# Attention with another order and PSUM plan, experts with sixteen three-pass down products and the ratio row by DMA

## The chip, the cores and the metric

The kernel runs on one core of one Trainium2 chip. The metric is the device time of one execution, in microseconds. Five engines work side by side, each with its own queue of instructions: TensorE (PE; its weight loads are PEld), VectorE (DVE), ScalarE (ACT), GpSimd (POOL) and SyncE (SP), which issues the DMAs here. They wait for one another through semaphores. TensorE writes into PSUM, which has eight banks of 512 fp32 columns on 128 partitions; GpSimd works on SBUF alone.

## What is computed

Eight sequences of 512 tokens, width 128, pass a token tower, four layers of causal linear attention with a feed-forward, and a gated layer of eight experts. All is fp32. Cut to what matters here:

```python
for i in range(DEPTH):                       # 4 layers, 8 heads of 16, buckets of 64 tokens
    h = layer_norm(x, ln1_g[i], ln1_b[i])
    q, k, v = (split(h @ wq[i]), split(h @ wk[i]), split(h @ wv[i]))
    # q: softmax over 16, k: exp; context and key sums of the buckets before (cumulative sums)
    att = causal_linear_attn(q, k, v)
    x = x + (att @ wo[i] + bo[i])
    h = layer_norm(x, ln2_g[i], ln2_b[i])
    x = x + (gelu(h @ w1[i] + b1[i]) @ w2[i] + b2[i])

top_p, _ = top_k(softmax(x @ Wg), 2)         # experts: all 8 for both of the two weights
top_p = top_p / sum(top_p)
for i in range(2):
    h = gelu(einsum('btd,edf->ebtf', x * top_p[..., i:i+1], W1) + b1)
    out = out + einsum('ebtf,efd->btd', h, W2) + sum(b2)
```

## The kernel before, in words

**Work and order.** Every engine's program is written out by hand, with `Fori` loops over pairs of sequences (4), layers (the first and last unrolled, two in a loop) and the batches of the experts (8, first and last unrolled). The two sequences of a pair are its halves, s = 0 and 1. Nothing but the order in each program and the semaphores sets the order of the work.

**Attention of a layer** (`layer_phases` in each engine's part). The first pair's front is done alone; then the loop `Fori(1, PAIRS)` runs three iterations, each with the front of one pair (transposes of the normalised input, L1421 to L1424; queries, L1362; keys and values, L1371; contexts of the buckets, L1381; transposes of the queries, L1394) and the back of the pair before (products of queries and contexts, L1399; transposes of the result, L1410; output product, L1413). VectorE takes the queries' maximum, masks the contexts (`masked`), divides (`attended`), and adds the residual (`attn_residual`), with the statistics of the next norm (`x_stats`). ScalarE copies the transposed tiles (`transposed`), takes the exponentials of queries and keys, copies v (`keys_values`) and normalises the next pair (`prepare_next`). GpSimd makes the cumulative sums over the buckets (`contexts`, L455, six additions of 0.47 us for a half) and the small chain of the norm's rstd (`back_rstd`), and adds the row bo. A last piece after the loop finishes the back of the last pair and goes over to the feed-forward.

**Banks.** Transposes and the output product of half s go through bank s (TB). Queries have banks 2 and 7 (QB), keys and values 3 and 4 (KVB), contexts 5, 6 and 7 (GB). The products of queries and contexts use banks 3 and 4 too, which is why TensorE waits for v of half 0 ahead of those of half 1:

```python
keys_values(0)
pe.wait_ge(v_ready[0], a + 1)
products(pair - 1, 1)
output(pair - 1, 0)
```

**Experts.** A batch is 32 units u (8 experts x 4 blocks of 128 hidden columns). TensorE's step u makes the up product of unit u + 3 in three passes of reduced-precision operands (hi x hi, lo x hi, hi x lo; L1505 to L1507) and a down product. VectorE multiplies the up product by the ratio row `rb` (L988), since the second weight is the first times a ratio of its token; ScalarE takes both gelus (L1212, L1213); VectorE adds them into one of four buffers `hid` (L1007). The down product of a unit is either whole (fp32, L1542) or three-pass (L1520 to L1522). The list `SPLIT` names the three-pass units: 12 of 32. For these GpSimd makes two parts, hi (L557) and lo (L560), into one of two buffers, and TensorE uses them `SPLIT_LAG` = 2 steps later. VectorE writes a `hid` buffer again only when GpSimd has split what was in it. During a batch the gate of the next batch is worked out at the steps named in `AT` and `GATE_AT`. In step 21 `input_transposes` transposes the next input and makes the ratio row with four outer products of `ratio` and the identity (L1497); ScalarE copies the row out of PSUM into `rb` (L1202).

## Time and profile before

| | |
|---|---|
| median of 3 runs | 1130.97 us (1130.14 to 1131.99) |
| the profiled execution | 1131.04 us, of which the span from the first to the last instruction 1128.9 us |
| mean granted TensorE clock | 0.989 of 2.4 GHz |
| TensorE matmuls busy | 1047.8 us, 93% of the span |
| VectorE busy | 822.6 us, 73% |
| ScalarE busy | 721.2 us, 64% |
| GpSimd busy | 653.5 us, 58% |
| an attention loop iteration (queries of one to queries of the next) | 16.4 us |
| a batch of the experts (steady) | 51.4 us |

Busy shares are means over stages with different limits, and a matmul's end is modelled, so TensorE's 93% does not tell where it waits. How long a piece of TensorE's work takes is read best from the starts of its weight loads: from one group's start to the next.

### The profile page before, as it was taken

How to read it: one execution, taken by the hardware profiler on the slowest of the kernel's cores; microseconds unless marked ns; L12 is line 12 of the kernel's file. 1: busy time of each engine (PE TensorE's matmuls, PEld its weight loads, DVE VectorE, ACT ScalarE, POOL GpSimd, SP SyncE). 2: the span in 40 equal slices, each digit the busy share in tenths (PEclk: the TensorE clock that was granted, in tenths of full speed). 3: DMA queues.
4: the chain of work that ended last, by engine and by line, in shares of the span. 5: the costliest groups of instructions: out<-in, count | busy, mean ns of one | idle time of the engine just before them, and what ended most of it. 6: DMA issues, size and time to landing. Idle time of an engine off the chain costs nothing.

```text
span 1128.9 us, 19391 instructions
## 1 busy us (share of the span) xinstructions
PE 1047.8 (93%) x5408; PEld 750.6 (66%) x5408; DVE 822.6 (73%) x2388; ACT 721.2 (64%) x1280; POOL 653.5 (58%) x976
## 2 busy tenths in 40 slices
PE   5999887788999899898999899899999999999998
PEld 2766655676667766776667766576766667676765
DVE  3777789767557765677557753688888988888886
ACT  2333556465565555765566555688878888888886
POOL 7732267876238642666238631476766766676755
PEclk9999999799999999999999999899999999999999
DMA  5100000000000010000000000000000000000000
GB/s 172 36 1 0 1 1 20 1 0 13 26 20 1 0 38 1 19 0 12 26 19 1 1 1 0 1 1 10 1 9 0 9 0 9 9 0 9 0 10 10
DMA packets 9323, 13.69 MB, mean 12 GB/s; under 512 B 1344, under 2 KB 6848, under 8 KB 9152
## 3 DMA queue, kind: packets, MB, share of 16 engines
q1 hardware_dynamic: 8256, 11.08, 3.2%
q0 software_dynamic: 1024, 2.10, 0.7%
q8 instruction: 19, 0.31, 0.1%
q14 instruction: 24, 0.20, 0.1%
HBM read 11.08 MB, written 2.10 MB: 12 GB/s over the span
## 4 chain that ended last, share of the span: by engine, by line
PE 54%; POOL 20%; issue 15%; DVE 8%; POOLq 1%; ACT 1%; DMA 0%; DVEq 0%
PE ps L1542 12%; POOL cm L455 8%; PE ps L1325 5%; PE ps L1505 5%; PE ps L1506 5%; PE ps L1507 5%; POOL rstd L317 4%; PE ps L259 3%; POOL x L327 3%; PE ps L1522 2%; PE ps L1520 2%; PE ps L1521 2%; PE ps L1295 2%; PE ps L1297 2%; PE ps L1296 2%
## 5 line engine op out<-in xcount | busy, mean ns | idle before, releaser
L1212 ACT ACTIVATE ps<-ps,c_moe 128x512 f32<-128x512 f32 x256 | 169.2, 661 | 63.5 <-DVE hT L988 61.7
L988 DVE TENSOR_TENSOR hT<-ps,rb 128x512 f32<-128x512 f32 x256 | 175.3, 685 | 36.9 <-PE ps L1507 33.2
L1213 ACT ACTIVATE pr<-hT,c_moe 128x512 f32<-128x512 f32 x256 | 182.9, 714 | 0.0
L1325 PE MATMUL ps<-g,w_f 128*128 128x512 f32 x320 | 164.3, 595 | 0.0
L1505 PE MATMUL ps<-x_hi,w_up_hi 128*128 (+1 forms) x256 | 159.1, 622 | 1.6 <-issue 1.6
L1097 ACT ACTIVATE g<-ps,w_f 128x512 f32<-128x512 f32 x160 | 108.2, 688 | 63.3 <-PE ps L1297 63.0
L455 POOL TENSOR_TENSOR cm<-cm 128x136 f32<-128x136 f32 x192 | 90.6, 472 | 56.2 <-DVE cm L853 43.6
L315 POOL TENSOR_TENSOR st_nmean<-st_mv,minus_t 128x4 f32<-128x4 f32 x80 | 16.0, 200 | 179.8 <-DVE st_mv L615 179.8
L1295 PE MATMUL ps<-x_hi,w_hi 128*128 128x512 f32 x160 | 102.4, 640 | 8.5 <-DVE x_lo L634 8.2
L1506 PE MATMUL ps<-x_lo,w_up_hi 128*128 (+1 forms) x256 | 101.6, 397 | 0.0
L1507 PE MATMUL ps<-x_hi,w_up_lo 128*128 (+1 forms) x256 | 101.5, 396 | 0.0
L800 DVE TENSOR_TENSOR x<-ps,x 128x512 f32 (+1 forms) x64 | 44.0, 687 | 74.4 <-PE ps L259 52.1
L1007 DVE TENSOR_TENSOR qT<-ps,pr 128x512 f32<-128x512 f32 x128 | 87.9, 687 | 9.1 <-ACT pr L1213 7.0
L1007 DVE TENSOR_TENSOR kT<-ps,pr 128x512 f32<-128x512 f32 x128 | 87.9, 687 | 8.9 <-ACT pr L1213 7.5
L557 POOL TENSOR_TENSOR hid_hi<-kT,one_t 128x512 fp32r<-128x512 f32 x56 | 58.3, 1040 | 62.0 <-DVE kT L1007 62.0
L1542 PE MATMUL ps<-qT,w_down 128*128 128x512 f32 x176 | 90.1, 593 | 0.0
L557 POOL TENSOR_TENSOR hid_hi<-qT,one_t 128x512 fp32r<-128x512 f32 x40 | 41.6, 1040 | 58.2 <-DVE qT L1007 58.2
L1542 PE MATMUL ps<-kT,w_down 128*128 128x512 f32 x144 | 74.2, 597 | 1.1 <-ACT yT L1206 1.0
L560 POOL TENSOR_TENSOR hid_lo<-kT,hid_hi 128x512 fp32r<-128x512 f32 x56 | 72.4, 1293 | 4.4
L1505 PEld LDWEIGHTS ps<-x_hi,w_up_hi 128*128 128x128 f32 x256 | 48.9, 191 | 38.8 <-issue 34.5
L1506 PEld LDWEIGHTS ps<-x_lo,w_up_hi 128*128 128x128 f32 x256 | 49.1, 192 | 36.8 <-issue 32.5
L259 PEld LDWEIGHTS ps<-con,n 128*128 128x128 f32 x352 | 42.1, 143 | 44.8 <-issue 40.6
(154 smaller groups left out, 2541.2 us busy)
## 6 DMA issues: line engine op xcount, KB each, us to landing
w_f<-ffn_w SPq DMA_DIRECT2D x5, 515.5 KB, 3.3
w_up<-moe_up SPq DMA_DIRECT2D x4, 512.0 KB, 3.7
out<-h_tok SPq DMA_DIRECT2D x8, 256.0 KB, 2.3
w_down<-moe_down SPq DMA_DIRECT2D x1, 1280.0 KB, 11.2
w_la<-attn_w SPq DMA_DIRECT2D x4, 257.0 KB, 2.7
w_dn<-moe_dn SPq DMA_DIRECT2D x4, 192.0 KB, 4.0
x<-emb,idx POOLq DMA_INDIRECT x32, 2.6
pos_sb<-pos SPq DMA_DIRECT2D x1, 256.0 KB, 2.6
```

Source lines behind the costliest of these rows:

```text
L455: ins = pool.tensor_tensor(cm[s][:, u, 0:CW], cm[s][:, u - 1, 0:CW], cm[s][:, u, 0:CW], ALU.add)
L988: dve.tensor_tensor(z2[u % 2][:, :], bank(MZB[u % 4]), rb[:, turn(b)], ALU.mult).then_inc(mz2_ready, 1)
L1007: dve.tensor_tensor(hid[u % 4][:, :], bank(MZB[u % 4]), g2[u % 2][:, :], ALU.add).then_inc(mh_ready, 1)
L1097: act.activation(g[u % 4][:, :], bank(ZB[u % 4]), ACT.Gelu, bias=w_f[:, c:c + 1]).then_inc(g_ready, 1)
L1212: act.activation(bank(MZB[u % 4]), bank(MZB[u % 4]), ACT.Gelu, bias=b1)
L1213: act.activation(g2[u % 2][:, :], z2[u % 2][:, :], ACT.Gelu, bias=b1).then_inc(mg_ready, 1)
L1295: pe.matmul(dst, w1_hi[:, w], h_hi[s], start=True, stop=False)
L1325: ins = pe.matmul(bank(YB[s]), w_f[:, FF + j * P:FF + (j + 1) * P], g[u % 4][:, :], start=(j == 0), stop=(j == J - 1))
L1505: pe.matmul(dst, w_up_hi[:, w], x1_hi[:, turn(b)], start=True, stop=False)
L1506: pe.matmul(dst, w_up_hi[:, w], x1_lo[:, turn(b)], start=False, stop=False)
L1507: pe.matmul(dst, w_up_lo[:, w], x1_hi[:, turn(b)], start=False, stop=True).then_inc(mz_ps, 1)
L1542: ins = pe.matmul(bank(MYB), w_down[:, w:w + P], hid[u % 4][:, :], start=(u == 0), stop=(u == E * J - 1))
```

## The change

Attention: the products of queries and contexts get banks of their own (`OB`: 3 and 4 for half 0, 5 and 6 for half 1), the output product goes to bank 2 (`WOB`) inside the loop, and the order changes on four engines; VectorE divides a half in one instruction in place of two (L867), and the residual reads the bank it is given. Experts: 16 units are three-pass, in an explicit list; five of them (`ACT_HI`) have their hi part made by ScalarE; the buffers of the parts are four (`RING`), and TensorE uses them three steps later. The ratio row of batches 1 to 7 is written to memory by SyncE and read back onto all partitions, and `GATE_AT` moves GpSimd's input product from unit 17 to 18. The step counter of the gate's statistics (`gst_seen`) becomes a step of another counter, with the same wait. The diff, cut to what matters:

```diff
 AT = dict(result_T=3, result=6, stats=2, gate_T=8, transposed=11, logits=12, top=15, share=18, input_T=21,
-          input_hi=24, ratios=25, input_lo=26)
-GATE_AT = dict(norm=1, ratio=15, input=17)
-
-
-
-SPLIT = [u for u in range(E * J) if u % 2 and u not in (3, 5, 19, E * J - 1)]
+          input_hi=24, input_lo=26)
+GATE_AT = dict(norm=1, ratio=15, input=18)
+
+
+
+SPLIT = [1, 7, 9, 10, 12, 13, 15, 18, 19, 21, 22, 23, 24, 26, 27, 28]
 WHOLE = [u for u in range(E * J) if u not in SPLIT]
-SPLIT_LAG = 2
+ACT_HI = [10, 13, 19, 24, 28]
+SPLIT_LAG = 3
+RING = 4
 DN_COLS = -(-len(SPLIT) // LAYERS) * P
...
         QB, KVB, GB = [2, 7], [3, 4], [5, 6, 7]
-        LAST_OB = [3, 5]
+        OB, WOB = [3, 5], 2
         FIRST_NB = [2, 7]
...
             sp.dma_start(w_f[:, :], ffn_w[LAYERS]).then_inc(d_f, 16)
-            with sp.Fori(0, B) as b:
+
+            def ratio_row(b, first=False):
+
+                sp.wait_ge(gden_ready, b + 1)
+                sp.dma_start(ratio_rows.rearrange("(t p) -> p t", p=P), ratio[:, :],
+                             allow_slow_non_contiguous=True).then_inc(rb_row, 16)
+                sp.wait_ge(rb_row, b * 16)
+                if not first:
+                    sp.wait_ge(mz2_ready, (b - 1) * (E * J))
+                sp.dma_start(rb[:, turn(b)], ratio_rows.partition_broadcast(P)).then_inc(rb_ready, 16)
+                sp.wait_ge(rb_ready, b * 16)
+
+            def store(b):
                 sp.wait_ge(out_ready, b + 1)
...
                              h_tok[:, bass.ds(b * T, T), :]).then_inc(d_out, 16)
+
+            ratio_row(1, True)
+            for b in range(B - 2):
+                store(b)
+                ratio_row(b + 2)
+            store(B - 2)
+            store(B - 1)
             sp.wait_ge(d_out, 16 * B)
...
                         contexts(pair, front, s)
+                    for s in range(2):
                         back_rstd(pair - 1, back, s)
...
-            def gate_ratio(stp, b):
+            def gate_ratio(stp, b, later=True):
                 pool.wait_ge(gap_ready, b + 1)
+                if later:
+                    pool.wait_ge(rb_row, (b - 1) * 16)
                 stp.done(pool.tensor_tensor(ratio[:, :], e_t[:, :], gap[:, :], ALU.pow))
...
-                at = b * len(SPLIT) + i
-                pool.wait_ge(mh_ready, b * (E * J) + (SPLIT[i] + 1))
+                u = SPLIT[i]
+                src = hid[u % 4][:, :]
                 if wait_used:
-                    pool.wait_ge(hid_used, at - 1)
-                src = hid[SPLIT[i] % 4][:, :]
-                pool.tensor_tensor(hid_hi[HB[i]][:, :], src, one_t[:, 0:1].broadcast_to([P, S]), ALU.mult
-                                   ).then_inc(hid_hi_ready, 1)
-                pool.wait_ge(hid_hi_ready, at + 1)
+                    pool.wait_ge(hid_used, b * len(SPLIT) + (i - RING + 1))
+                if u in ACT_HI:
+                    pool.wait_ge(act_hi_ready, b * len(ACT_HI) + (ACT_HI.index(u) + 1))
+                else:
+                    own = len(SPLIT) - len(ACT_HI)
+                    pool.wait_ge(mh_ready, b * (E * J) + (u + 1))
+                    pool.tensor_tensor(hid_hi[HB[i]][:, :], src, one_t[:, 0:1].broadcast_to([P, S]), ALU.mult
+                                       ).then_inc(hid_hi_ready, 1)
+                    pool.wait_ge(hid_hi_ready, b * own + (i + 1 - sum(a < u for a in ACT_HI)))
                 pool.tensor_tensor(hid_lo[HB[i]][:, :], src, hid_hi[HB[i]][:, :].bitcast(F32), ALU.subtract
...
                     attended(pair - 1, back, 1)
-                    for s in range(2):
-                        attn_residual(pair - 1, back, s)
-                        masked(pair, s)
-                        x_stats(back, s, pair - 1, k_of(pair - 1))
+                    attn_residual(pair - 1, back, 0, WOB)
+                    masked(pair, 0)
+                    x_stats(back, 0, pair - 1, k_of(pair - 1))
+                    masked(pair, 1)
+                    attn_residual(pair - 1, back, 1, WOB)
+                    x_stats(back, 1, pair - 1, k_of(pair - 1))
                     front.close()
...
                 for s in range(2):
-                    attended(PAIRS - 1, stp, s, LAST_OB[s])
+                    attended(PAIRS - 1, stp, s)
                     ff_split(0, s)
                 for s in range(2):
-                    attn_residual(PAIRS - 1, stp, s)
+                    attn_residual(PAIRS - 1, stp, s, TB[s])
                     x_stats(stp, s, PAIRS - 1, k_of(PAIRS - 1))
...
                         affine(w_la, 4 * P, k_of(pair), s, TB[s])
+                    exp_queries(pair, 0)
                     transposed(pair - 1, 0, aT_ps, aT, aT_ready)
-                    exp_queries(pair, 0)
+                    exp_queries(pair, 1)
                     keys_values(pair, 0)
-                    exp_queries(pair, 1)
                     prepare_next(pair, 0)
+                    keys_values(pair, 1)
+                    transposed(pair - 1, 1, aT_ps, aT, aT_ready)
                     transposed(pair, 0, qT_ps, qT, qT_ready)
-                    transposed(pair - 1, 1, aT_ps, aT, aT_ready)
-                    keys_values(pair, 1)
                     prepare_next(pair, 1)
...
             def ratios(b):
-                act.activation(rb[:, turn(b)], bank(GLB), ACT.Copy).then_inc(rb_ready, 1)
+                act.activation(rb[:, turn(b)], bank(GLB), ACT.Copy).then_inc(rb_first, 1)
...
                 act.activation(yT[0][:, :], bank(MYB), ACT.Identity, bias=b2_twice[:, 0:1]).then_inc(myT_ready, 1)
+
+            def round_hidden(b, u, first):
+                i = SPLIT.index(u)
+                act.wait_ge(mh_ready, b * (E * J) + (u + 1))
+                if i >= RING or not first:
+                    act.wait_ge(hid_used, b * len(SPLIT) + (i - RING + 1))
+                act.activation(hid_hi[HB[i]][:, :], hid[u % 4][:, :], ACT.Copy).then_inc(act_hi_ready, 1)
...
                     act.activation(g2[u % 2][:, :], z2[u % 2][:, :], ACT.Gelu, bias=b1).then_inc(mg_ready, 1)
+                    if u - 1 in ACT_HI:
+                        round_hidden(b, u - 1, first)
                     if u == 1 and not first:
...
                     pe.wait_ge(hT_ready[s], k_of(pair) + 1)
+                    if s == 0 and later:
+                        pe.wait_ge(t_free[1], k_of(pair))
                     if s == 1 and later:
...
-                def contexts(pair, s):
+                def contexts(pair, s, later=False):
...
                         pe.wait_ge(qs_ready[1], layer * PAIRS + pair + 1)
+                        if later:
+                            pe.wait_ge(att_ready[1], layer * PAIRS + pair)
                     else:
...
                     pe.wait_ge(eq_ready[s], layer * PAIRS + pair + 1)
-                    pe.wait_ge(t_free[s], k_of(pair) + 1)
                     transposes(pe, TB[s], lambda t: eq[s][:, t * P:(t + 1) * P]).then_inc(qT_ps[s], 1)
-                def products(pair, s, at=KVB[0]):
+                def products(pair, s):
...
                         ctx_u = zero_ctx[:, :] if u == 0 else cm[s][:, u - 1, :]
-                        ins = pe.matmul(bank(at + t // 2)[r:r + BUCKET, (t % 2) * OW:(t % 2 + 1) * OW],
+                        c = (t % 2) * 2 * P
+                        ins = pe.matmul(bank(OB[s] + t // 2)[r:r + BUCKET, c:c + OW],
                                         qT[s][:, u * BUCKET:(u + 1) * BUCKET], ctx_u, start=True, stop=True)
...
-                def output(pair, s):
+                def output(pair, s, dst):
                     pe.wait_ge(aT_ready[s], layer * PAIRS + pair + 1)
                     for t in range(T):
-                        ins = pe.matmul(bank(TB[s])[:, t * P:(t + 1) * P], aT[s][:, t * P:(t + 1) * P],
+                        ins = pe.matmul(bank(dst)[:, t * P:(t + 1) * P], aT[s][:, t * P:(t + 1) * P],
                                         w_la[:, 3 * P:4 * P], start=True, stop=True)
...
                     contexts(0, s)
+                    pe.wait_ge(t_free[s], k_of(0) + 1)
                     query_transposes(0, s)
...
                     queries(pair, 1, True)
+                    products(pair - 1, 1)
                     pe.wait_ge(att_ready[0], a)
...
                     keys_values(0)
-                    pe.wait_ge(v_ready[0], a + 1)
-                    products(pair - 1, 1)
-                    output(pair - 1, 0)
-                    contexts(pair, 0)
+                    pe.wait_ge(qs_ready[0], a + 1)
+                    output(pair - 1, 0, WOB)
+                    contexts(pair, 0, True)
+                    keys_values(1)
+                    attended_transposes(1)
                     query_transposes(pair, 0)
-                    pe.wait_ge(att_ready[1], a)
-                    attended_transposes(1)
-                    keys_values(1)
-                    output(pair - 1, 1)
                     contexts(pair, 1)
+                    pe.wait_ge(t_free[0], k_of(pair) + 1)
+                    output(pair - 1, 1, WOB)
                     query_transposes(pair, 1)
...
                 pe.wait_ge(n_ready[0], k + 1)
+                pe.wait_ge(t_free[1], k)
                 transposes(pe, FIRST_NB[0], lambda t: n[0][:, t, :]).then_inc(nT_ps[0], 1)
...
                 for s in range(2):
-                    products(PAIRS - 1, s, LAST_OB[s])
+                    products(PAIRS - 1, s)
                 for s in range(2):
...
-            def input_transposes(b):
+            def input_transposes(b, first=False):
                 pe.wait_ge(xs_ready, b + 1)
-                transposes(pe, GTB, lambda t: xs[:, t, :])
-                for t in range(T):
-                    ins = pe.matmul(bank(GLB)[:, t * P:(t + 1) * P], ratio[:, t:t + 1].broadcast_to([P, P]), ident,
-                                    start=True, stop=True)
+                ins = transposes(pe, GTB, lambda t: xs[:, t, :])
+                if first:
+                    for t in range(T):
+                        ins = pe.matmul(bank(GLB)[:, t * P:(t + 1) * P], ratio[:, t:t + 1].broadcast_to([P, P]), ident,
+                                        start=True, stop=True)
                 ins.then_inc(xs_ps, 1)
...
```

TensorE in the attention loop, from the queries of half 1 to the contexts of half 0, before (nrm is the divided result, kT its transpose, yT the exponential of the keys, v the values):

```order
L1368 MATMUL ps<-w_la,hT 128x128 [waits cm_ready_1,hT_ready_1]
L1368 MATMUL ps<-w_la,hT 128x128 x3
L259 MATMUL ps<-con,nrm 128x128 [waits att_ready_0]
L259 MATMUL ps<-con,nrm 128x128 x3
L1375 MATMUL ps<-w_la,hT 128x256 x4
L1447 REGISTER_ALU
L1406 MATMUL ps<-zero_ctx,qT 64x144 [waits ctx_ready_1,qT_ready_1,v_ready_0]
L1406 MATMUL ps<-cm,qT 64x144 x7
L1416 MATMUL ps<-w_la,kT 128x128 [waits aT_ready_0]
L1416 MATMUL ps<-w_la,kT 128x128 x3
L1390 MATMUL ps<-v,yT 128x136 [waits qs_ready_1,v_ready_0]
L1390 MATMUL ps<-v,yT 128x136 x6
```

Here the products of half 1 stand behind the keys and wait for v. TensorE at the same place of the changed program:

```order
L1407 MATMUL ps<-w_la,hT 128x128 [waits cm_ready_1,hT_ready_1]
L1407 MATMUL ps<-w_la,hT 128x128 x3
L1447 MATMUL ps<-zero_ctx,qT 64x144 [waits ctx_ready_1,qT_ready_1]
L1447 MATMUL ps<-cm,qT 64x144 x7
L263 MATMUL ps<-con,nrm 128x128 [waits att_ready_0]
L263 MATMUL ps<-con,nrm 128x128 x3
L1414 MATMUL ps<-w_la,hT 128x256 x4
L1490 REGISTER_ALU
L1457 MATMUL ps<-w_la,kT 128x128 [waits aT_ready_0,qs_ready_0]
L1457 MATMUL ps<-w_la,kT 128x128 x3
L1431 MATMUL ps<-v,yT 128x136 [waits att_ready_1,qs_ready_1,v_ready_0]
L1431 MATMUL ps<-v,yT 128x136 x6
```

The products of half 1 stand right behind the queries without a wait for v, the output product and the contexts of half 0 follow the keys, and the contexts now wait for the divided result of half 1.

TensorE in the experts' steady loop, around the input transposes, before:

```order
L1505 MATMUL ps<-x_hi,w_up_hi 128x512
L1506 MATMUL ps<-x_lo,w_up_hi 128x512
L1507 MATMUL ps<-x_hi,w_up_lo 128x512
L259 MATMUL ps<-con,nrm 128x128 [waits xs_ready]
L259 MATMUL ps<-con,nrm 128x128 x3
L1497 MATMUL ps<-con,ratio 128x128 x4
L1528 REGISTER_ALU
L1505 MATMUL ps<-x_hi,w_up_hi 128x512 [waits mh_ready]
L1506 MATMUL ps<-x_lo,w_up_hi 128x512
L1507 MATMUL ps<-x_hi,w_up_lo 128x512
```

The outer products of the ratio follow the transposes, and the next up product follows them. TensorE at the same place of the changed program:

```order
L1563 REGISTER_ALU
L1564 MATMUL ps<-hid_hi,w_dn_hi 128x512 [waits hid_split]
L1565 MATMUL ps<-hid_lo,w_dn_hi 128x512
L1566 MATMUL ps<-hid_hi,w_dn_lo 128x512
L263 MATMUL ps<-con,nrm 128x128 [waits xs_ready]
L263 MATMUL ps<-con,nrm 128x128 x3
L1572 REGISTER_ALU
L1549 MATMUL ps<-x_hi,w_up_hi 128x512 [waits mh_ready]
L1550 MATMUL ps<-x_lo,w_up_hi 128x512
L1551 MATMUL ps<-x_hi,w_up_lo 128x512
L1563 REGISTER_ALU
L1564 MATMUL ps<-hid_hi,w_dn_hi 128x512 [waits hid_split]
```

The four outer products of the ratio are gone, and a three-pass product stands ahead of the transposes and another behind the next up product.

## Rows read from the trace of the kernel before

Times are us from the span's start. The stretch from 355.9 us is the attention loop's second iteration in layer 1, the one from 870 us a steady batch of the experts.

**Rows 1.** Two stretches: length; PE, PEld, DVE, ACT, POOL busy; clock, DMA, GB/s.

```profile
355.90:372.30 16.40, 15.35 (x134) 13.08 (x133) 11.80 (x44) 10.44 (x24) 11.57 (x24) 1.00 0.00 0
...
870.00:921.40 51.40, 51.23 (x202) 35.29 (x201) 44.59 (x84) 42.50 (x69) 35.05 (x34) 1.00 0.02 5
```

**Rows 2.** Timeline of the attention iteration: TensorE's weight loads (start, length, idle before).

```profile
358.35 1.60 PEld L1375 LDWEIGHTS ps<-w_la,hT 128*128 128x128 f32 x8
...
361.10 0.13 PEld L1406 LDWEIGHTS ps<-zero_ctx,qT 128*64 128x64 f32 x1 [1.15 <-ACT v L1142]
...
362.23 0.97 PEld L1416 LDWEIGHTS ps<-w_la,kT 128*128 128x128 f32 x8 [0.20 <-issue]
...
363.32 0.99 PEld L1390 LDWEIGHTS ps<-v,yT 64*128 64x128 f32 x14
...
364.78 0.42 PEld L259 LDWEIGHTS ps<-con,pr 128*128 128x128 f32 x4 [0.47 <-issue]
...
365.60 1.60 PEld L1375 LDWEIGHTS ps<-w_la,hT 128*128 128x128 f32 x8
```

**Rows 3.** The same stretch: ScalarE's second half of keys and values.

```profile
360.39 0.38 ACT L1141 ACTIVATE yT<-ps 128x256 f32<-128x256 f32 x1
...
360.67 0.38 ACT L1142 ACTIVATE v<-ps 128x256 f32<-128x256 f32 x1
```

**Rows 4.** Timelines of a layer's first iteration: GpSimd's sum, then TensorE's weight loads.

```profile
339.43 3.22 POOL L455 TENSOR_TENSOR cm<-cm 128x136 f32<-128x136 f32 x6
...
341.48 0.47 PEld L259 LDWEIGHTS ps<-con,nrm 128*128 128x128 f32 x4
...
346.89 0.99 PEld L1390 LDWEIGHTS ps<-v,yT 64*128 64x128 f32 x14
```

**Rows 5.** Timeline of layer 0, second iteration: TensorE's first products.

```profile
227.92 0.13 PEld L1406 LDWEIGHTS ps<-zero_ctx,qT 128*64 128x64 f32 x1 [1.48 <-issue]
```

**Rows 6.** Timeline of an expert batch: TensorE's weight loads.

```profile
906.12 0.97 PEld L1497 LDWEIGHTS ps<-con,ratio 128*128 128x128 f32 x8
907.01 0.19 PEld L1505 LDWEIGHTS ps<-x_hi,w_up_hi 128*128 128x128 f32 x1
...
907.58 0.42 PEld L1542 LDWEIGHTS ps<-qT,w_down 128*128 128x128 f32 x2
908.24 0.19 PEld L1505 LDWEIGHTS ps<-x_hi,w_up_hi 128*128 128x128 f32 x1 [0.24 <-issue]
...
909.14 0.19 PEld L1520 LDWEIGHTS ps<-hid_hi,w_dn_hi 128*128 128x128 f32 x1
...
909.84 0.19 PEld L1505 LDWEIGHTS ps<-x_hi,w_up_hi 128*128 128x128 f32 x1
...
910.54 0.42 PEld L1542 LDWEIGHTS ps<-kT,w_down 128*128 128x128 f32 x2
```

**Rows 7.** The same batch: GpSimd.

```profile
898.58 1.04 POOL L557 TENSOR_TENSOR hid_hi<-kT,one_t 128x512 fp32r<-128x512 f32 x1 [0.20 <-DVE kT L1007]
899.70 1.29 POOL L560 TENSOR_TENSOR hid_lo<-kT,hid_hi 128x512 fp32r<-128x512 f32 x1
900.95 1.04 POOL L545 TENSOR_TENSOR nrm<-n,p 128x512 f32<-128x512 f32 x1
```

**Rows 8.** The same batch: ScalarE, one unit and the next.

```profile
899.72 0.71 ACT L1213 ACTIVATE pr<-hT,c_moe 128x512 f32<-128x512 f32 x1
...
900.98 0.71 ACT L1213 ACTIVATE pr<-hT,c_moe 128x512 f32<-128x512 f32 x1
```

**Rows 9.** The same batch: GpSimd's end of the ratio, VectorE's first product of the next batch.

```profile
898.19 0.20 POOL L541 TENSOR_TENSOR gden<-ratio,one_t 128x4 f32<-128x4 f32 x1
...
918.50 0.69 DVE L988 TENSOR_TENSOR hT<-ps,rb 128x512 f32<-128x512 f32 x1 [0.17 <-PE ps L1507]
```

**Rows 10.** DMA issues: line or tiles, queue, count, KB each, us to landing.

```profile
x<-emb,idx POOLq DMA_INDIRECT x32, 2.6
...
rows<-tok_rows SPq DMA_DIRECT2D x1, 192.0 KB, 3.1
```

70 lines of the change are left out of this document (34 added, 36 removed).

## Prediction

> **What bounds the kernel now.** I read the table of stretches first, then TensorE's weight-load queue row by row in one attention iteration and one expert batch, and only then the other engines beside it. In those stretches [rows 1] TensorE is busy 15.35 of 16.40 us and 51.23 of 51.40 us; VectorE, ScalarE and GpSimd have over 4 us free in each, and the granted clock is 1.00 (2.4 GHz). The loops run 4 layers x 3 such iterations and 8 such batches, so most of the time is TensorE's work or a wait of TensorE.
>
> In the attention iteration two waits stand out [rows 2]. The products of half 1 (L1406, zero_ctx) start at 361.10, 1.15 us after the key and value weights end (358.35 + 1.60), released by ScalarE's copy of v. The query transposes at 364.78 come 0.47 us after the group before them, where a plain wait on a semaphore costs 0.20, as at 362.23. Without these (1.12 and 0.27 us) the iteration would be 15.0 us. The expert batch has no such hole; there only less work on TensorE helps.
>
> **Attention, part by part.** Today the products of half 1 write banks 3 and 4, which hold the new keys and values, so they wait until ScalarE has read them. ScalarE's second exponential starts at 360.39 and the last copy of v ends at 360.67 + 0.38 = 361.05 [rows 3]: from the last key weights to v ready it is 1.10 us. The change puts those products into banks 5 and 6 and ahead of the keys, where TensorE needs nothing of ScalarE's, and lays the output product of half 0 (362.23 to 363.32, 1.09 us [rows 2]) behind the keys. So 1.09 us of work covers 1.10 us of read-out, and about 0.05 us of wait is left before the contexts of half 0. The output product goes to bank 2, so the query transposes no longer wait for the residual: 0.27 us gone too. What is late next: behind the second keys TensorE now has two groups of transposes (0.82 us from 364.78 to 365.60 [rows 2]) before the contexts of half 1, which need v of half 1, 1.10 us after those keys. That is a new wait of about 0.3 us. New iteration: 15.0 + 0.05 + 0.3 = 15.4 us, **1.0 us less**.
>
> The other moved waits. With the output in bank 2 the next queries wait for the residual of half 1. VectorE now masks half 1 before that residual instead of after it; the queries stand behind two groups of transposes and the products, so it has over 2 us: covered. On GpSimd the two cumulative sums (3.22 us each [rows 4]) run back to back now, and the two rstd chains follow; nothing in the loop waits for those before the next iteration's statistics. At the end of a layer the transposes into bank 2 wait for that residual, where they waited for the mask; one follows the other at once, so I take nothing, between minus and plus 0.5 us a layer.
>
> First iteration of a layer: here the products of half 1 now stand too early. GpSimd ends their sum at 339.43 + 3.22 = 342.65, and TensorE would be there at 341.48 [rows 4]: a new wait of 1.2 us, with the transposes (0.44), keys (1.63) and the output product queued behind it. From 342.70, adding 1.13 for the products and 0.44, 1.63 and 1.10, the contexts start at 347.0; they start at 346.89 now [rows 4]. So this iteration gains nothing and loses about 0.15. In layer 0 the next iteration's first products wait 1.48 us for GpSimd anyway [rows 5], which swallows a loss of that size.
>
> Attention: 4 layers x 2 iterations x 1.0 - 3 x 0.15 = **7.5 us less**.
>
> **Experts, part by part.** A whole (fp32) down product takes 0.66 us until the next weights and makes the up product behind it 0.90 us instead of 0.70: 0.86 together. A three-pass one takes 0.70 [rows 6]. Four more of them: 4 x 0.16 = 0.64 us a batch, over 8 batches 5.1. The ratio's four outer products take 906.12 to 907.01 [rows 6], 0.89 us, and leave seven batches: 6.2. ScalarE's copy of that row goes too, off the path.
>
> What is added. On GpSimd a rounding pair takes 1.12 + 1.25 = 2.37 us from start to start, a low part alone 1.25 [rows 7]. Eleven pairs and five low parts are 32.3 us where twelve pairs were 28.4: its 35.05 us a batch [rows 1] become 39 of 50, on average covered. Locally it is tight: units 21, 22, 23, 24, 26 and 27 are five pairs and one low part, 13.1 us, from about 0.5 us after step 21 begins. TensorE uses the low part of 27 in step 30. Its steps between (0.70 for an up, 0.70 for a three-pass, 0.86 for a whole product, 0.4 for the four input transposes, half of the 0.82 in [rows 2]; the 0.89 above is gone) begin 13.4 us after step 21 and its up product comes first: 14.1. So GpSimd has about 0.4 us to spare, and I count no wait for it.
>
> ScalarE is the nearer limit. It takes 1.26 us a unit where it runs without a gap [rows 8]. TensorE's steps 22 to 28, mostly three-pass, are now 9.3 us; ScalarE has seven units, 8.8, and two copies (x_hi, and the rounding of unit 24) that I take as half a unit each: 10.1. The lead of three units absorbs part of the 0.8; the rest is a wait where step 29 needs unit 28. Bounds: nothing and 0.8. I take 0.35, a little under the middle because of the lead. 8 x 0.35 = 2.8 us given back.
>
> The ratio row: SyncE now writes 512 ratios to memory and reads them back onto 128 partitions. The ratio is done at 898.4 and the first product that uses it starts at 918.50 [rows 9]: 20.1 us of cover. No row shows such a transfer. From below it costs what a gather of 128 rows does, 2.6 us, from above, for 512 pieces, four times that, 10.4; a broadcast of 192 KB took 3.1 [rows 10]. So 5.7 to 13.5 us, hidden at both ends. On SyncE's queue the output store stands behind it, and waits for a later event in any case. I count nothing.
>
> The Trainium skill's page "DMA: Bandwidth & Descriptors" (section "Rules for kernel authors") speaks against this transfer: a last dimension that is not contiguous lowers to one descriptor per element and should be rearranged. By that rule the row is slow, and the sum is the same as long as it stays under the cover.
>
> The renamed step counter of the norm costs nothing: the same instructions with the same wait.
>
> Experts: 5.1 + 6.2 - 2.8 = **8.5 us less**. Both: 16.0. The profiled execution took 1131.04 us (span 1128.9 and 2.1 around it), 0.07 above the median of the three runs: 1131.0 - 16.0 = **1115 us**.
>
> **Rivals.** About 0.2%, 2.3 us, is what a measurement of this kernel can tell from no change.
> (a) The attention order only moves the wait, and the contexts of half 0 or half 1 wait a whole read-out. For: v still comes 1.10 us after the keys in both halves. Against: the work that now stands between. Experts alone: 1131.0 - 8.5 = 1122.5.
> (b) More comes free: both attention waits go whole in eight iterations (8 x 1.4 - 0.5 = 10.7) and the experts wait for nothing (11.3): 1109.
> (c) GpSimd becomes the bound of the last third of a batch. A late low part of unit u also holds VectorE's sum of unit u + 4, which has its buffer, and that holds TensorE's up products, so lateness feeds itself. For: 0.4 us to spare over eleven instructions. Against: their times are steady. Each us beyond the spare costs 8; from 2.0 us a batch the kernel is slower than before, and at 2.6 it takes 1136.
> (d) The ratio row comes after its 20.1 us. One us late costs 7; a row of 24 us gives 1115 + 27 = 1142. This is what the page's rule would do if each piece cost twice what a gathered row costs. Against: the 13.5 above.
> (e) The parts cancel, or the instructions do not move as the code says: 1131. Against: the order as built shows both moves.
>
> **Numbers.** Forecast 0.68 (its own range 1110 to 1120), (a) 0.12, (b) 0.12, (c) 0.04, (d) 0.02, (e) 0.02. The range 1108 to 1123 takes in the forecast, (a) and (b). Faster by over 0.2%: forecast, (a), (b) and a mild (c), 0.93; same, (e) and a little of (c), 0.03; slower, the rest, 0.04.
>
> **What would show it.** Right: iterations of 15.4 us, a layer's first as long as now; the zero_ctx products never released by v, and once a layer by GpSimd's sum; a short wait of the contexts of half 1 on v; a batch of about 50.2 us without outer products, with a small wait near unit 28. Wrong: iterations still near 16.4, TensorE waiting for the low parts, VectorE waiting for the ratio's DMA.

## The result: 11.5 us faster, less than forecast

| | before | after |
|---|---|---|
| median | 1131.48 us (1130.14 to 1132.01, 4 runs) | 1119.61 us (1118.89 to 1120.73, 4 runs) |
| ratio | | 0.9898, 95% interval 0.9881 to 0.9915 |
| the profiled execution | 1131.04 us, span 1128.9 | 1120.73 us, span 1118.8 |
| an attention loop iteration | 16.41 us | 15.08 us |
| a batch of the experts (steady) | 51.37 us | 50.71 us |

The forecast was 1115, with a range of 1108 to 1123. The two stretches that answer to [rows 1], in the table of stretches after the change:

```profile
355.25:370.33 15.08, 15.08 (x135) 13.22 (x134) 11.68 (x42) 10.34 (x24) 11.21 (x23) 1.00 0.00 1
863.80:914.50 50.70, 50.19 (x197) 34.92 (x196) 44.09 (x83) 43.83 (x73) 38.76 (x38) 1.00 0.04 10
```

In the attention iteration this table shows TensorE busy throughout (a matmul's end is modelled, so the small waits below do not show in it). In the batch it has half a microsecond of holes where before it had 0.17: TensorE's work fell by more than the time did.

**Attention.** TensorE's weight loads of the iteration that answers to [rows 2]:

```profile
357.47 0.13 PEld L1447 LDWEIGHTS ps<-zero_ctx,qT 128*64 128x64 f32 x1
...
360.61 1.08 PEld L1457 LDWEIGHTS ps<-w_la,kT 128*128 128x128 f32 x8
361.81 0.99 PEld L1431 LDWEIGHTS ps<-v,yT 64*128 64x128 f32 x14
...
365.09 0.47 PEld L263 LDWEIGHTS ps<-con,pr 128*128 128x128 f32 x4
365.73 0.99 PEld L1431 LDWEIGHTS ps<-v,yT 64*128 64x128 f32 x14 [0.17 <-ACT v L1172]
366.85 0.97 PEld L1457 LDWEIGHTS ps<-w_la,kT 128*128 128x128 f32 x8
```

The zero_ctx products no longer wait for v (1.15 us in [rows 2]). What is left is small: the contexts of half 0 start 1.20 us after the output product, which takes 1.09 without a wait, and those of half 1 0.64 us after a group of transposes that takes 0.43. Beside these 0.3 us of new waits some more went. The contexts of half 1 and the output product behind them, up to the next iteration's first products, take 3.08 us (365.73 to 368.81). Before, with the output product ahead of the contexts, the same work took 3.56 (367.23 to 370.79):

```profile
367.23 1.08 PEld L1416 LDWEIGHTS ps<-w_la,kT 128*128 128x128 f32 x8
...
370.79 0.13 PEld L1406 LDWEIGHTS ps<-zero_ctx,qT 128*64 128x64 f32 x1 [0.17 <-issue]
```

The first iteration of a layer shows the new wait for GpSimd's sum where [rows 4] had none (GpSimd, then TensorE):

```profile
339.02 3.23 POOL L478 TENSOR_TENSOR cm<-cm 128x136 f32<-128x136 f32 x6
```

```profile
342.36 0.13 PEld L1447 LDWEIGHTS ps<-zero_ctx,qT 128*64 128x64 f32 x1 [1.21 <-issue]
```

**The end of a layer and the clock.** A layer's tail is what stands behind its attention loop, up to the feed-forward. TensorE's holes in layer 0's tail before:

```profile
264.31 0.13 PEld L1406 LDWEIGHTS ps<-zero_ctx,qT 128*64 128x64 f32 x1 [1.78 <-issue]
...
267.23 0.42 PEld L259 LDWEIGHTS ps<-con,nrm 128*128 128x128 f32 x4 [1.34 <-DVE nrm L867]
```

The same tail after: TensorE, then VectorE.

```profile
262.85 0.42 PEld L263 LDWEIGHTS ps<-con,nrm 128*128 128x128 f32 x4 [0.33 <-DVE nrm L895]
265.35 0.42 PEld L263 LDWEIGHTS ps<-con,nrm 128*128 128x128 f32 x4 [2.08 <-DVE nrm L895]
265.74 0.19 PEld L1332 LDWEIGHTS ps<-x_hi,w_hi 128*128 128x128 f32 x1
```

```profile
262.72 0.42 DVE L662 CAST x_hi<-hT 128x512 fp32r<-128x512 f32 x1
263.17 0.69 DVE L664 TENSOR_TENSOR x_lo<-hT,x_hi 128x512 fp32r<-128x512 f32 x1
263.78 0.18 DVE L891 COPY qeps<-ps 128x32 f32<-128x32 f32 x1
...
264.61 0.69 DVE L895 TENSOR_TENSOR nrm<-ps,rden 128x512 f32<-128x512 f32 x1
```

The feed-forward's first split (x_hi, x_lo, 1.06 us) stands on VectorE between the two divisions, as it did before, and TensorE now waits 2.08 us for the second one. The holes are smaller in sum, but the last one, right ahead of the feed-forward, grew from 1.34 us. About one us behind it the granted clock falls to 0.50, which is 1.2 GHz (table of stretches: the start of the feed-forward, and after it):

```profile
266.00:267.00 1.00, 1.00 (x7) 0.87 (x6) 0.36 (x1) 0.93 (x2) 0.42 (x1) 0.78 0.09 25
267.00:270.00 3.00, 3.00 (x13) 2.71 (x13) 1.48 (x7) 1.89 (x3) 0.00 (x0) 0.50 0.00 0
270.00:271.00 1.00, 1.00 (x9) 0.96 (x9) 0.63 (x7) 0.43 (x1) 0.35 (x2) 1.00 0.00 0
```

That feed-forward takes 61.1 us, where it took 59.7 before; the last layer's takes 61.5 for 60.1, with the same fall at its start. In layers 1 and 2 the clock stays at 1.00.

So the 10.1 us between the two spans come about like this: the attention stretches are 10.4 us shorter, the feed-forwards of layers 0 and 3 are 2.9 longer and those of layers 1 and 2 0.4, what lies ahead of the first of them 0.6 longer, and from the gate to the end it is 3.6 less. Some 0.7 of these 3.6 lie in the gate itself, where the clock is at 0.50 for 3.4 us in this profiled execution and for 6.8 in that of the kernel before.

**Experts.** TensorE's weight loads at its two new waits in a batch, and VectorE beside the first:

```profile
867.37 0.19 PEld L1549 LDWEIGHTS ps<-x_hi,w_up_hi 128*128 128x128 f32 x1 [0.24 <-issue]
...
868.80 0.30 PEld L1586 LDWEIGHTS ps<-qT,w_down 128*128 128x128 f32 x2 [0.58 <-DVE qT L1037]
...
906.15 0.19 PEld L1549 LDWEIGHTS ps<-x_hi,w_up_hi 128*128 128x128 f32 x1
...
907.44 0.19 PEld L1549 LDWEIGHTS ps<-x_hi,w_up_hi 128*128 128x128 f32 x1 [0.63 <-issue]
```

```profile
866.29 0.29 DVE L840 BATCH_NORM_STATS2 st<-h_tok 128x6 f32 x1
...
867.49 0.66 DVE L1018 TENSOR_TENSOR hT<-ps,rb 128x512 f32<-128x512 f32 x1
868.07 0.68 DVE L1037 TENSOR_TENSOR qT<-ps,pr 128x512 f32<-128x512 f32 x1
```

The first stands in step 3: from its up product to its whole down product it is 1.43 us (867.37 to 868.80), where 0.90 is usual; 0.12 of this comes back in the next step (0.57 us from its up product to its three-pass one, where 0.70 is usual), and 0.41 us stays. The whole product of unit 3 waits for VectorE's sum (868.07), and that stands behind the gate's statistics (866.29 to 867.49). Before, the three-pass product of unit 1 stood in this step, ahead of the whole one, and covered it; with a lag of three it stands in step 4. TensorE in step 3 before:

```profile
876.05 0.19 PEld L1520 LDWEIGHTS ps<-hid_hi,w_dn_hi 128*128 128x128 f32 x1
...
876.75 0.42 PEld L1542 LDWEIGHTS ps<-qT,w_down 128*128 128x128 f32 x2
```

The second is the one that the prediction names, near unit 28, 0.46 us net. With both taken off, the batch is 49.84 us, 1.53 less than before, which is just what the prediction takes off TensorE's work (0.64 + 0.89). ScalarE and VectorE ahead of the second wait:

```profile
901.84 0.66 ACT L1249 ACTIVATE ps<-ps,c_moe 128x512 f32<-128x512 f32 x1
...
903.03 0.67 ACT L1249 ACTIVATE ps<-ps,c_moe 128x512 f32<-128x512 f32 x1
903.60 0.74 ACT L1250 ACTIVATE pr<-hT,c_moe 128x512 f32<-128x512 f32 x1
905.16 0.66 ACT L1249 ACTIVATE ps<-ps,c_moe 128x512 f32<-128x512 f32 x1 [0.83 <-DVE hT L1018]
```

```profile
903.24 0.69 DVE L1037 TENSOR_TENSOR qT<-ps,pr 128x512 f32<-128x512 f32 x1 [0.42 <-ACT pr L1250]
903.85 0.68 DVE L1012 TENSOR_TENSOR x_lo<-ps,x_hi 128x512 f32 x1
904.45 0.68 DVE L1018 TENSOR_TENSOR hT<-ps,rb 128x512 f32<-128x512 f32 x1
```

VectorE waits 0.42 us for ScalarE, then does the low part of the next input ahead of the product with the ratio, and ScalarE idles 0.83 us for that product. The order on VectorE is not new; before, it cost TensorE nothing:

```profile
912.35 0.68 DVE L982 TENSOR_TENSOR x_lo<-ps,x_hi 128x512 f32 x1
912.95 0.68 DVE L988 TENSOR_TENSOR hT<-ps,rb 128x512 f32<-128x512 f32 x1
```

What is new is what lies around it: TensorE's shorter steps, and ScalarE's rounding of unit 24.

**The ratio row.** SyncE's DMA issues, its wait and the read's time to landing in that batch, and when GpSimd has the ratio:

```profile
890.74 0.36 SPq L307 DMA_DIRECT2D ratio_rows<-ratio  x1
901.03 0.33 SPq L312 DMA_DIRECT2D rb<-ratio_rows  x1
```

```profile
SPq L312 <- DMA ratio_rows<-ratio: 9.9, 1, 9.9
```

```profile
rb<-ratio_rows SPq DMA_DIRECT2D x1, 256.0 KB, 3.4
```

```profile
890.52 0.20 POOL L567 TENSOR_TENSOR gden<-ratio,one_t 128x4 f32<-128x4 f32 x1
```

The write of 2 KB takes 9.9 us by SyncE's wait (8.9 to 10.5 over the batches, from its issue to the read's), the read back 3.4 here (3.4 to 5.2 over the batches, median 5.0). A slow write and a quick read go together: from the ratio (890.72) to the row (901.03 + 3.4) it is 13.7 us here and 13.7 to 14.2 over the batches, just above the 13.5 that the prediction gave as its upper end. VectorE's first product of the next batch is at 910.08 ([rows 9] have it for the kernel before): over 5 us of cover are left.

### The profile page after: what moved, and what is told of

It reads as the page before. It is cut to its first block, busy times and chain, and to the rows that moved or that the text cites. A ratio compares the mean times of both kernels' runs of the same rounds, so it can differ in the third digit from the quotient of the medians.

```text
span 1118.8 us, 19548 instructions
## 1 busy us (share of the span) xinstructions
PE 1042.7 (93%) x5384; PEld 753.6 (67%) x5384; DVE 818.7 (73%) x2356; ACT 731.4 (65%) x1313; POOL 690.9 (62%) x1000
## 4 chain that ended last, share of the span: by engine, by line
PE 56%; issue 14%; POOL 13%; DVE 11%; ACT 4%; POOLq 1%; DMA 0%; DVEq 0%; ACTq 0%
PE ps L1586 8%; PE ps L1362 6%; PE ps L263 5%; PE ps L1549 4%; PE ps L1550 4%; PE ps L1551 4%; POOL cm L478 4%; PE ps L1414 3%; POOL rstd L340 2%; PE ps L1564 2%; PE ps L1566 2%; PE ps L1565 2%; PE ps L1447 2%; PE ps L1332 2%; PE ps L1457 2%
## 5 line engine op out<-in xcount | busy, mean ns | idle before, releaser
L1018 DVE TENSOR_TENSOR hT<-ps,rb 128x512 f32<-128x512 f32 x256 | 174.5, 682 | 13.7 <-PE ps L1551 13.0
L1549 PE MATMUL ps<-x_hi,w_up_hi 128*128 (+1 forms) x256 | 148.6, 581 | 3.0 <-issue 1.6
L590 POOL TENSOR_TENSOR hid_lo<-qT,hid_hi 128x512 fp32r<-128x512 f32 x72 | 93.0, 1291 | 4.7
L587 POOL TENSOR_TENSOR hid_hi<-qT,one_t 128x512 fp32r<-128x512 f32 x56 | 58.3, 1042 | 46.5 <-DVE qT L1037 46.5
L1085 ACT ACTIVATE hT<-ps,w_f 128x512 f32<-128x512 f32 x40 | 30.6, 776 | 64.4 <-PE ps L263 64.4
## 6 DMA issues: line engine op xcount, KB each, us to landing
w_down<-moe_down SPq DMA_DIRECT2D x1, 1024.0 KB, 10.1
```

Source lines behind the costliest of these rows:

```text
L590: pool.tensor_tensor(hid_lo[HB[i]][:, :], src, hid_hi[HB[i]][:, :].bitcast(F32), ALU.subtract).then_inc(hid_split, 1)
L1018: dve.tensor_tensor(z2[u % 2][:, :], bank(MZB[u % 4]), rb[:, turn(b)], ALU.mult).then_inc(mz2_ready, 1)
L1549: pe.matmul(dst, w_up_hi[:, w], x1_hi[:, turn(b)], start=True, stop=False)
```

## Experiments

Ratios are against the kernel before, run on the same chip beside each experiment; the change itself has 0.9898, so a step of 0.001 is 1.1 us. Each ratio's 95% interval reaches some 1.5 us to either side, so a difference of 2 us between two experiments is not clear of noise by itself; there the traces' batches and tails carry the reading.

### The attention part alone, the experts' part alone

Kernel before with the attention hunks of the change (banks, orders), or with the others.

```diff
-        LAST_OB = [3, 5]
+        OB, WOB = [3, 5], 2
...
+                    products(pair - 1, 1)
                     pe.wait_ge(att_ready[0], a)
```

> The attention part of the change alone, on the kernel before. Theory 1, from the trace after the change: the steady iterations become 15.1 us where they were 16.4, a layer's first stays at 16.7, and the attention stretches lose 10.4 us in all, but 2.7 us of it come back in the feed-forwards of layers 0 and 3, whose first 3 to 4 us then run at the lower granted clock: about 7.7 us less, ratio 0.993. Rival, the prediction's term as written: 15.4 us an iteration, 7.5 us less, with no fall of the clock. Rival 2: the fall of the clock has nothing to do with the attention part: 10.4 us less, ratio 0.991. The total tells theory 1 from rival 2, the iterations and the clock tell theory 1 from the prediction.

Measured: 1123.42 us, ratio 0.9927 [0.9914, 0.9941], 8.3 us less. The attention stretches (from a layer's first maximum of the queries to the feed-forward) lose 10.7 us in all, steady iterations are 15.1 us, and the clock falls at the start of the feed-forwards of layers 0 and 3, the first of which takes 1.3 us longer. Theory 1 holds, but for a layer's first iteration, which gets shorter too (16.2 us).

```diff
-SPLIT_LAG = 2
+ACT_HI = [10, 13, 19, 24, 28]
+SPLIT_LAG = 3
+RING = 4
```

> The experts' part of the change alone, on the kernel before. Theory 1, from the trace after the change: a steady batch is 50.7 us where it was 51.4, since 1.53 us of TensorE's work a batch go (four cheaper down products, four outer products) and 0.87 us of new waits come, 0.41 before the whole down product of unit 3 and 0.46 before the up product in step 29; in all about 4 us less, ratio 0.996. Rival, the prediction: only one new wait of 0.35 us, a batch of 50.2 us, 8.5 us less, ratio 0.9925. If the sum of this and of the attention part alone is not the whole change's 11.9 us, the parts act on one another.

Measured: 1128.28 us, ratio 0.9969 [0.9957, 0.998], 3.5 us less, with a batch of 50.62 us. The two new waits are there, and the clock does not fall at any layer's end. Theory 1 holds; the forecast term of 8.5 does not. The product of the two ratios is 0.9896: the parts add up.

### The two waits of the experts

```diff
-AT = dict(result_T=3, result=6, stats=2, ...
+AT = dict(result_T=3, result=6, stats=4, ...
```

> The changed kernel with VectorE's statistics of the gate behind unit 4 in place of unit 2. Theory 1: the whole down product of unit 3 waits for VectorE's sum of unit 3, which these statistics (1.3 us) hold back, because the three-pass product of unit 1 that stood in that step and covered it now stands one step later. With the statistics two units later the wait of 0.41 us goes in seven batches: 2.9 us less than the changed kernel, ratio to the kernel before about 0.987. Rival: the statistics only hold back a later unit's sum, and the wait moves to the whole product of unit 5 or 6: no change, 0.9895.

Measured: 1117.42 us, ratio 0.9878 [0.9863, 0.9893], 2.3 us less than the change, with intervals that overlap. The wait in step 3 is gone and does not come back at unit 5 or 6, but the batch is only 0.25 us shorter (50.46): the wait in step 29 grew from 0.46 to 0.58.

```diff
-          input_hi=24, input_lo=26)
+          input_hi=24, input_lo=24)
```

> The changed kernel with VectorE's low part of the next input behind unit 24 in place of unit 26. Theory 1: the wait in step 29 is VectorE's order: the low part (0.6 us) stands just ahead of unit 28's product with the ratio, on which ScalarE then idles 0.83 us; two units earlier VectorE has 0.45 us idle. The wait of 0.46 us goes in most of eight batches: about 3 us less than the changed kernel, ratio to the kernel before about 0.987. Rival, the prediction's reason: ScalarE has 10.1 us of work over steps that take TensorE 9.3 us, so it is late whatever VectorE does first: less than 0.8 us less, 0.989.

Measured: 1116.52 us, ratio 0.9864 [0.9848, 0.9879], 3.8 us less than the change, with a batch of 50.30. ScalarE does the same work, in another order of VectorE's, and TensorE's steps 28 and 29 (its weight loads) are:

```profile
903.00 0.19 PEld L1549 LDWEIGHTS ps<-x_hi,w_up_hi 128*128 128x128 f32 x1
...
903.71 0.19 PEld L1549 LDWEIGHTS ps<-x_hi,w_up_hi 128*128 128x128 f32 x1
...
906.82 0.19 PEld L1564 LDWEIGHTS ps<-hid_hi,w_dn_hi 128*128 128x128 f32 x1 [0.22 <-POOL hid_lo L590]
```

From step 28's up product to step 29's it is 0.71 us here, as without a wait, where it was 1.29 (906.15 to 907.44) after the change. So another order on VectorE is enough to take the wait away, with all of ScalarE's work in place. It does not show that ScalarE's rounding has no part in it, since the old order did no harm before the change; no run takes that rounding away without giving it to another engine. Late next is GpSimd: the last row waits for a low part.

### GpSimd's limit

```diff
-ACT_HI = [10, 13, 19, 24, 28]
+ACT_HI = [10, 13, 19, 28]
```

> The changed kernel with unit 24's hi part made by GpSimd again, not by ScalarE. It tells what the prediction's two limits of the last third of a batch are worth. If ScalarE's work is the limit (the prediction's reason for the wait in step 29), 0.6 us less of it takes that wait away, 0.46 x 8 = 3.7 us less. If GpSimd is the limit (rival (c)), it now has 1.1 us more to do in a stretch where the trace shows 0.2 to 0.4 us between the end of a low part and its use: TensorE waits for the low parts of units 24 to 28, 0.7 to 0.9 us a batch, 5 to 7 us more at least, and more than that if the lateness feeds itself through VectorE's sums. I expect the second: ratio to the kernel before 0.994 to 0.997.

Measured: 1126.39 us, ratio 0.9955 [0.9941, 0.9969], 6.4 us more than the change. TensorE waits for GpSimd three times in the last third of a batch:

```profile
907.91 0.19 PEld L1564 LDWEIGHTS ps<-hid_hi,w_dn_hi 128*128 128x128 f32 x1 [0.88 <-POOL hid_lo L590]
...
910.28 0.19 PEld L1564 LDWEIGHTS ps<-hid_hi,w_dn_hi 128*128 128x128 f32 x1 [0.44 <-POOL hid_lo L590]
...
912.64 0.19 PEld L1564 LDWEIGHTS ps<-hid_hi,w_dn_hi 128*128 128x128 f32 x1 [0.28 <-POOL hid_lo L590]
```

A batch grows by 0.66 us for 1.1 us more of GpSimd's work. That is a balance. Measured from one up product to the next, steps 27, 29 and 30 get 1.2 us longer together, and step 28 gets 0.6 us shorter, down to 0.70, as the wait at its end is gone. TensorE had just been held for longer than that wait, so this does not tell what ScalarE's rounding does to it. Rival (c) of the prediction names a real limit, right behind the others. About the whole addition comes through, and no more: the lateness did not grow on itself here.

### The ratio row

```diff
+            if u == AT["ratios"]:
+                ratios(b + 1)
...
-                ins = transposes(pe, GTB, lambda t: xs[:, t, :])
-                if first:
-                    for t in range(T):
+                transposes(pe, GTB, lambda t: xs[:, t, :])
+                for t in range(T):
```

> The changed kernel with the ratio row as before: four outer products on TensorE in step 21 of batches 0 to 6 and ScalarE's copy of the row at unit 25, no transfer. The prediction's term: 0.89 us x 7 = 6.2 us more than the changed kernel, ratio to the kernel before about 0.995. Rival: the copy, 0.6 us of ScalarE's in the stretch where it is behind, makes the wait in step 29 longer: up to 0.6 x 7 more, about 10 us more, 0.998. Rival 2: the products fill time in which TensorE waits later anyway (step 29), so that part of the 0.46 us of wait is paid by them: about 3 to 4 us more, 0.993.

Measured: 1125.78 us, ratio 0.995 [0.9937, 0.9964], 5.9 us more than the change. The term of 6.2 holds. A batch is 0.75 us longer and not 0.89, since the wait in step 29 is 0.17 us shorter: rival 2 is there, in small.

```diff
                 sp.wait_ge(rb_row, (b - 1) * 32 + 16)
+                sp.dma_start(ratio_rows.rearrange("(t p) -> p t", p=P), ratio[:, :],
+                             allow_slow_non_contiguous=True).then_inc(rb_row, 16)
+                sp.wait_ge(rb_row, b * 32)
```

> The changed kernel with the ratio row written to memory twice, one write after the other, before it is read back. One write takes 9.9 us and the read 5.0, 15.3 us from the ratio to the row; VectorE uses it 19.5 us after the ratio, so about 4 us of cover are left. The second write adds about 10.1 us: the row is 6.1 us late. The prediction's rival (d) says that one us late costs 7 in all: 43 us more than the changed kernel, 1162, slower than before. Theory: VectorE's first product of a batch runs 2.5 us ahead of what TensorE needs (the sum of unit 0 ends 1.06 us before step 0, its down product starts 1.44 after), so only 3.6 us a batch come through: 25 us more, 1145. Rival: transfers do not set it at all: no change.

Measured: 1134.09 us, ratio 1.0015 [1.0005, 1.0024], 13.2 us more than the change: slightly slower than before. Neither size was right. One row takes some 13.7 us and not the 15.3 from which the expectation starts, and the two writes here took 8.1 and 9.2 us (issue to issue), so the row came some 22 us after the ratio and not 25.4. VectorE at the turn of the batch:

```profile
919.34 0.69 DVE L1021 TENSOR_TENSOR hT<-ps,rb 128x512 f32<-128x512 f32 x1 [2.96 <-PE ps L1554]
```

The view names TensorE's product as the releaser, but that had been done for long: what ended last is the row, whose read was issued at 914.30 and takes 3.2 to 5.0 us to land in this run. The row is some 3 us late (22 us after the ratio, where VectorE's product stood at 19.4 after the change), and a batch grows by 2.0 us on the mean. So the row's cover is real and over 5 us wide, and each us beyond it costs less than one a batch.

### The tail of a layer

```diff
+                ff_split(0, 0)
                 for s in range(2):
                     attended(PAIRS - 1, stp, s)
-                    ff_split(0, s)
+                ff_split(0, 1)
```

> The changed kernel with VectorE's split of the feed-forward's first half moved ahead of the last pair's divisions in each layer's tail (its input is there by then, and VectorE idles 1.1 us before the first division). Theory: in the tail VectorE now sets when the second half's transposes start; TensorE idles 2.08 us there, and in 5 of the 16 tails profiled with the new attention the feed-forward then begins at the lower granted clock. With the split earlier the second division ends about 0.75 us earlier, and the hole halves: 4 x 0.75 = 3.0 us less than the changed kernel, and about 1.6 more where the clock no longer falls, 4.6 in all, ratio to the kernel before about 0.9855. Rival: the fall hangs on the whole tail and not on this hole; then 3.0 us less and the clock still falls in one or two tails. Rival 2: something else than VectorE starts the feed-forward: no change.

Measured: 1117.0 us, ratio 0.9877 [0.9861, 0.9892], 2.4 us less than the change, half of what was expected, with intervals that overlap. TensorE's two groups of transposes in layer 1's tail, then the split on VectorE:

```profile
387.16 0.42 PEld L263 LDWEIGHTS ps<-con,nrm 128*128 128x128 f32 x4 [0.97 <-DVE nrm L895]
388.60 0.42 PEld L263 LDWEIGHTS ps<-con,nrm 128*128 128x128 f32 x4 [1.02 <-DVE nrm L895]
```

```profile
384.06 0.73 DVE L662 CAST x_hi<-hT 128x512 fp32r<-128x512 f32 x1 [0.35 <-ACT hT L1086]
384.82 0.84 DVE L664 TENSOR_TENSOR x_lo<-hT,x_hi 128x512 fp32r<-128x512 f32 x1
```

The holes of 0.3 and 2.08 us have become two of 1.0, and the clock does not fall in any of the four tails. But a tail is only 0.3 us shorter and not 0.75: the split takes 1.5 us here, where it took 1.06.

> The attention part alone, on the kernel before, with the first split ahead of the divisions in the tail. It tells whether the fall of the clock in the feed-forward belongs to the hole in the tail. So far the clock fell in 8 of 24 tails profiled with the new attention and in none of 8 with this split ahead. Theory: no fall in these four tails either, the tails 0.3 us shorter each, and the time 1.3 + 1.7 = 3 us below the attention part alone: about 1120.5, ratio to the kernel before 0.990. Rival: the clock falls in one or two of four tails, and only the 1.3 us stay: 1122, 0.9917.

The edit is the same, on the attention part alone. Measured: 1118.67 us, ratio 0.9877 [0.9862, 0.9892], 5.7 us below the attention part alone, more than the 3 expected, with no fall of the clock in four tails. Over all profiles: with the new attention the clock fell in 10 of 28 tails, with the split moved ahead in 0 of 16 (eight of these are of the two kernels below), and in none of 8 with the old attention. What in the tail holds the clock up, the shorter holes or the other spread of the work, these runs don't tell. One thing does not fit: the ratio is the same 0.9877 with the experts' part (above) and without it, though that part alone is worth 3.5 us. The two intervals allow a good part of this, and the two profiled spans are 2.0 us apart (1115.3 and 1117.3); the rest stays open.

### The moves together

The three moves on VectorE in one kernel (statistics, low part, split):

> The changed kernel with all three moves on VectorE: the gate's statistics behind unit 4, the low part of the next input behind unit 24, the first split ahead of the divisions in the tail. Theory: alone the first took 2.2 us off because 0.12 us a batch of what it gave came back as wait in step 29; with the low part moved too, both waits go whole, 0.41 x 7 + 0.46 x 8 = 6.5 us, a batch of 49.9 us; with the tail's 3.0 to 4.6 that is 1108.5 to 1110.1 us. Rival: what is late next (the low parts, of which TensorE uses two 0.2 to 0.3 us after they end) takes part of it: a batch of 50.1 us, about 1111.

Measured: 1111.2 us, ratio 0.9818 [0.9804, 0.9831], with a batch of 50.01 us. It is the rival's size: both waits go but for 0.1 us in step 28, and the low parts take back a little, with waits of 0.16 and 0.26 us for them.

```diff
-                    if u == 0 and not first:
+                    if u == 1 and not first:
                         pe.wait_ge(myT_ready, b)
...
-                    if u in WHOLE:
+                    for v in [0] if u == 1 else [u] if u and u in WHOLE else []:
```

> The three moves on VectorE and one more on TensorE: the down product of unit 0 stands in step 1, behind the up product of unit 4, and not in step 0, where it waits 0.5 us (0.62 at the weights) for ScalarE to have copied the batch before out of its bank. Theory: that wait is older than the change and is covered now: 0.45 us in seven batches, 3.2 us less than the three moves alone, about 1108, ratio to the kernel before 0.979, a batch of 49.55 us. Rival: the later product makes step 1 to 4 late for VectorE's sums, and the same time is waited elsewhere: 1111.

Measured: 1110.53 us, ratio 0.9804 [0.9791, 0.9818], with a batch of 49.83. The wait at the start of a batch goes, but only 0.18 us of some 0.42 stay: step 8 and step 28 are now 0.1 us longer each. The rival holds for the most part; which engine holds TensorE there was not followed. This is the fastest version here, though against the three moves alone the intervals overlap.

## Why the prediction came near, and where it missed

The forecast was 16.0 us less, and 11.5 were found (by the ratio; 11.9 by the medians). Most of the mechanisms named were there, but in both parts terms were mis-sized or missing. That the attention part comes near its term is luck, as two misses cancel there; the experts' part gave less than half of its term. Rival (a) is not what brought the total up: no contexts wait a whole read-out.

- **Attention, steady iterations: right in kind, too small.** The two waits went, the new waits came where named and sum up as named (0.11 and 0.21 us, 0.05 and 0.3 said). Not counted were 0.48 us that the output product gains by standing behind the contexts of half 1, and 0.2 us lost from the queries to the next group, so an iteration is 15.08 us and not 15.4: 8 x 0.33 = 2.6 us more than forecast. Rival (b) has 10.7 for the attention, beside the 10.4 found in these stretches, but by another way: it leaves out the new waits.
- **A layer's first iteration: the wait right, the sum a little off.** The wait for GpSimd is 1.21 us (1.2 said). From the queries to the contexts of half 0 it takes 7.68 us (339.05 to 346.73), 0.25 more than before where 0.15 was said; but the second half gains here too, and the iteration is 16.20 us where it was 16.43.
- **Tail: missed.** It was taken as nothing between minus and plus 0.5 us, and the time to the feed-forward agrees with that. But TensorE's last hole there got longer, and behind it the clock fell in two layers: 1.2 to 1.4 us each in the profiled execution, which no term had. With it the attention part is worth 8.3 us beside the forecast 7.5: one miss paid for the other, which is luck.
- **TensorE's work in the experts: right.** 1.53 us a batch said and found; the outer products alone cost 5.9 us when put back, 6.2 said.
- **What was given back in the experts: mis-sized, and one wait not seen.** Of 8.5 us 3.5 were found. The step that failed is the one that looks for new waits only in the last third of a batch. The lag of three also takes unit 1's product out of step 3, where it had covered VectorE's statistics: 0.41 x 7 = 2.9 us. At step 29 the wait was 0.46 and not 0.35, 0.9 us in all, and the sum behind it was wrong: ScalarE's 10.1 us against TensorE's 9.3. Back to back a unit takes ScalarE 1.19 us (901.84 to 903.03), not the 1.26 of [rows 8], and the two copies some 0.5 each, so its work there is 9.3 us, where TensorE's steps 22 to 28 are 9.1 without the wait: 0.2 us too much and not 0.8. ScalarE is nearly full, but it idles 0.83 us for VectorE in that very stretch, and the wait went with another order on VectorE and all of ScalarE's work in place.
- **Two small terms not counted.** The feed-forwards of all four layers are 0.2 us longer in every profile with the experts' part (those of layers 1 and 2 take 60.02 us after the change where they took 59.80), 0.9 us in all. GpSimd splits the weights of the three-pass products during them, 512 columns in each where there were 384; that this is the reason was not tested. And the last batch, which has no next input to transpose, takes 47.35 us where it took 46.87, though it has less work on TensorE: its low parts come late. By the terms it would have been some 0.3 us shorter. With the 2.9 and 0.9 us above, these misses (0.9 and 0.8) leave some 3.0 of the 8.5, beside 3.5 measured.

TensorE's wait for a low part in the last batch:

```profile
1110.55 0.19 PEld L1564 LDWEIGHTS ps<-hid_hi,w_dn_hi 128*128 128x128 f32 x1 [1.29 <-POOL hid_lo L590]
```

- **GpSimd and rival (c):** no wait in a steady batch, as said, with 0.2 to 0.5 us between a low part and its use. The last batch and the experiment on unit 24 show how near the limit is: 1.1 us more of work cost 6.4, where the rival's price for what is beyond the spare 0.4 gives 5.6.
- **Ratio row and rival (d):** hidden, as said, but with over 5 us to spare and not 7 to 14. The row took 13.7 to 14.2 us, just above the range given. The write took 9.9 us for 2 KB, near the upper end that was taken for it (10.4); the read back took 5.0 in the median where 3.1 was taken. The rival's price is too high: some 3 us late cost 13.2 us, not 21. The Trainium skill's page "DMA: Bandwidth & Descriptors" (section "Rules for kernel authors"), cited in the prediction, has one descriptor per element for such a write, and the profile agrees: 3808 more packets under 512 B than before, 544 for each of the seven transfers of 512 ratios.

Open stays why the first batches' starts differ between profiles (the clock falls at the gate in all of them, for 3.4 to 10.2 us), and the tail's hold on the clock, as said.

## What to carry to other kernels

When work moves by one step, look not only for what the moved work will wait for, but for what it had covered where it stood: a hole opens there, at the engine that was just late enough before. The two new waits of the experts went, and the hole in the tail halved, by moving one instruction of VectorE, which is not the bottleneck, by a few places; so when a change gives less than its work is worth, try the order of VectorE's queue before its amount. An order that did no harm before can do so when the steps around it get shorter. And when a hole on TensorE grows while the total shrinks, read the granted clock behind it: here its fall cost 1.2 to 1.4 us at a time.
